# A cross-attention decoder layer: order of the weighting and projection pieces on TensorE, and two small broadcasts

**Profile.** One profiled execution on the slowest core, in us unless ns is written; L12 is line 12 of the kernel. 1 busy time (PEld: TensorE's weight loads), 2 busy tenths in 40 slices (PEclk: granted clock), 3 DMA queues, 4 the chain that ended last, 5 costly groups with the idle time before them and its releaser, 6 DMA issues.

```text
span 753.7 us, 28515 instructions
## 1 busy us (share of the span) xinstructions
PE 700.8 (93%) x11278; PEld 544.7 (72%) x11279; DVE 551.5 (73%) x1204; ACT 515.7 (68%) x734; POOL 219.4 (29%) x278
## 2 busy tenths in 40 slices
PE   3786789999999999999999999999999999998777
PEld 1563477777777777777777778777777777786456
DVE  6777688877777777777777777777777777763653
ACT  1343457777777777777777777777777777767687
POOL 4111333333333333333333333333333333330000
PEclk9876899999999999999999999999999999999999
DMA  7202887788888888888888888888888888750001
GB/s 153 51 0 75 195 185 170 175 174 191 193 193 196 190 195 191 196 190 193 193 193 192 194 191 195 190 192 186 197 188 194 186 195 196 168 138 9 1 13 37
DMA packets 106725, 119.81 MB, mean 159 GB/s; under 512 B 31264, under 2 KB 84288, under 8 KB 106688
## 3 DMA queue, kind: packets, MB, share of 16 engines
q1 hardware_dynamic: 106688, 119.29, 70.6%
HBM read 90.11 MB, written 29.16 MB: 158 GB/s over the span
## 4 chain that ended last, share of the span: by engine, by line
PE 84%; DVE 6%; ACT 4%; issue 2%; DMA 2%; POOL 1%; SPq 0%; DVEq 0%; ACTq 0%; POOLq 0%
PE psS L818 22%; PE psV L745 22%; PE psA L731 11%; PE psA L717 11%; PE psA L709 6%; PE psM L845 2%; ACT hT L582 2%; PE psM L772 1%; PE psS L885 1%; PE psS L911 1%; PE psM L765 1%; DMA qhl_scratch<-qhl 1%; DMA bo_r<-in_L_xattn_bo_dram 1%; DVE qe L1238 1%; DVE stat L1331 1%
## 5 line engine op out<-in xcount | busy, mean ns | idle before, releaser
L546 ACT ACTIVATE probs<-psS 125x896 f32<-125x896 f32 x384 | 349.1, 920 | 163.3 <-PE psS L818 160.8
L467 POOL COPY stack<-mb 57x750 int32<-57x750 int32 x256 | 202.8, 847 | 396.6 <-DVE mb L1227 371.1
L818 PE MATMUL psS<-qs,stack 121*128 121x112 bf16 x3072 | 212.2, 214 | 5.4 <-ACT probs L546 2.6
L818 PEld LDWEIGHTS psS<-qs,stack 121*128 121x128 bf16 x3072 | 167.5, 98 | 41.3 <-issue 33.1
L745 PE MATMUL psV<-probs,vt 125*32 125x112 f32 x6144 | 188.8, 263 | 1.4 <-issue 1.2
L745 PEld LDWEIGHTS psV<-probs,vt 125*32 125x32 f32 x6144 | 141.7, 110 | 61.5 <-issue 38.5
L731 PE MATMUL psA<-wvT,ctxT 128*125 128x128 f32 x768 | 105.7, 280 | 1.1 <-DVE vt L1279 0.5
L717 PE MATMUL psA<-ctxT,wkT 128*128 128x500 f32 x192 | 102.3, 616 | 3.8 <-DVE khl L1268 3.4
L731 PEld LDWEIGHTS psA<-wvT,ctxT 128*125 128x125 f32 x768 | 91.5, 188 | 2.5 <-DVE khl L1268 1.4
L1215 DVE TENSOR_SCALAR_CACHE_REDUCE m<-mask_in 57x1500 bf16<-57x1500 int32 x32 | 54.8, 1712 | 39.8 <-issue 39.7
L1279 DVE COPY vt<-psA 125x512 f32<-125x512 f32 x96 | 63.2, 685 | 16.4 <-PE psA L731 15.8
(11 more groups left out here) (196 smaller groups left out, 550.1 us busy)
## 6 DMA issues: line engine op xcount, KB each, us to landing
stack<-khl_scratch SPq DMA_DIRECT2D x64, 750.0 KB, 9.7
khl_scratch<-khl SPq DMA_DIRECT2D x32, 750.0 KB, 3.7
cin<-in_ctx_dram SPq DMA_DIRECT2D x32, 672.0 KB
mask_in<-in_mask_BxSxS_ik_dram SPq DMA_DIRECT2D x32, 281.2 KB
qhl_scratch<-qhl SPq DMA_DIRECT2D x32, 112.0 KB, 7.1
qs<-qhl_scratch SPq DMA_DIRECT2D x64, 56.0 KB, 2.0
cin<-in_ctx_dram SPq DMA_DIRECT2D x32, 78.0 KB
mask_in<-in_mask_BxSxS_ik_dram SPq DMA_DIRECT2D x32, 46.9 KB
```

Of the source, the lines that this page charges most:

```text
L467: nc.gpsimd.tensor_copy(stack[CROW:ROWS, s.par(1), g * S2:(g + 1) * S2].bitcast(I32), mb[CROW:ROWS, :].bitcast(I32)).then_inc(rep_done, 1)
L546: nc.scalar.activation(probs[:, t % 4, :].rearrange("p (h n) -> p h n", h=2), psS[0:KP, 2 * (t % 2):2 * (t % 2) + 2, 0:G * GQ // 2], ACT.E ...
L818: last = nc.tensor.matmul(psS[:, 2 * (t % 2) + g // 4, (g % 4) * GQ:(g % 4 + 1) * GQ], keys_of(s.u, g, t), qs[0:ROWS, s.u, g, :], start=Tr ...
```

**Starting point.**

- median of 3 runs: 759.08 us (754.92 to 761.5)
- profiled execution: 755.78 us
- its span in the trace: 753.7 us
- mean granted TensorE clock: 0.973 of full speed
- TensorE matmul / weight load busy: 700.8 us (93%) / 544.7 us (72%)
- VectorE / ScalarE / GpSimd busy: 551.5 us (73%) / 515.7 us (68%) / 219.4 us (29%)
- bytes moved: 119.81 MB, 159 GB/s over the span

**Reference program.**

```python
x = x + self_attention(layernorm(x))            # causal, inner size 64
# cross attention, for each batch
Q, K, V = (proj(a, W, bias) for (a, W, bias) in ((layernorm(x), Wq, bq), (ctx, Wk, bk), (ctx, Wv, bv)))
scores = einsum('bhqd,bhkd->bhqk', Q, K) / sqrt(8)
scores = where(mask == 0, -1e9, scores)         # mask: (32, 56, 1500)
o = einsum('bhqk,bhkd->bhqd', softmax(scores), V)
x = x + (o.transpose(0, 2, 1, 3).reshape(b, -1, 128) @ Wo.T + bo)
# feed-forward, inner size 512, weights rounded to -1, 0 and 1, gelu and a layernorm between
x = x + ffn(layernorm(x))
```

**Modification.**

- The weighting runs over three tiles at a time, after tiles 1, 4, 7 and 10, where it ran over two, after every odd tile; `probs` has six buffers and had four.
- The transposes are at tiles 0, 1 and 3 (before: 0, 1, 2), the key projections at 4 to 6 (before: 3 to 5), the value projections at 7 to 9 (before: 6 to 8).
- The flag broadcast at tile 2 is a bf16 matmul over all 128 partitions, with zeros in the rows that hold no flag; it was an f32 matmul over 57.
- The matmul with `sel_den` is gone. VectorE spreads the denominators with a `stream_shuffle` within each 32 partitions, then takes the reciprocal as before. The constants for `sel_den` are gone from the start.
- To make room, some buffers of self attention and of the feed-forward part lie in `stack`.

The diff, cut to its core:

```diff
@@ -177,14 +167,15 @@
         stack = sb("stack", [128, 2, G * S2 + PAD], BF16)
         qs = sb("qs", [128, 2, G, GQ], BF16)
         vt = sb("vt", [KP, 2, KT, G, 32])
-        probs = sb("probs", [KP, 4, G * GQ])
+        probs = sb("probs", [KP, 6, G * GQ])
         mask_in = sb("mask_in", [128, S2], I32)
         m01 = sb("m01", [128, S2], BF16)
         mb = sb("mb", [128, S2], BF16)
         all_keys = sb("all_keys", [128, 1])
         masked = sb("masked", [128, 1])
         some = sb("some", [128, 1])
-        some_d = sb("some_d", [128, S])
+        some_d = sb("some_d", [128, S], BF16)
+        ones_b = sb("ones_b", [128, 128], BF16)
         qz = sb("qz", [D, S])
         qe = sb("qe", [D, 2, S])
         qhl = sb("qhl", [D, 2, 2, 2 * S], BF16)
...
@@ -199,13 +190,22 @@
         nmaxT = sb("nmaxT", [G, GQ], BF16)
         even = sb("even", [D, 2, S])
         own = sb("own", [D, 2, S])
+        den = sb("den", [D, 2, S])
         rec = sb("rec", [D, 2, S])
         oT = sb("oT", [D, 2, 2 * S])
         hid = stack[:, :, :].rearrange("p a n -> p (a n)")[:, 0:2 * NP * F].bitcast(F32).rearrange(
             "p (n f) -> p n f", f=F)
-        hn = sb("hn", [TOK, 2, F])
-        hT = sb("hT", [D, 2, FC, TOK])
+
+        flat = stack[:, :, :].rearrange("p a n -> p (a n)")
+        h0, h1, h2 = 2 * NP * F, 2 * NP * F + 4 * F, 2 * NP * F + 4 * F + 4 * FC * TOK
+        w1 = 4 * QUAD * TOK
+        q1T = flat[0:E1, 0:w1].bitcast(F32).rearrange("p (u n) -> p u n", u=2)
+        k1T = flat[0:E1, w1:2 * w1].bitcast(F32).rearrange("p (u n) -> p u n", u=2)
+        v1 = flat[0:TOK, 2 * w1:2 * w1 + 4 * QUAD * E1].bitcast(F32).rearrange("p (u k e) -> p u k e", u=2, k=QUAD)
+        hn = flat[0:TOK, h0:h1].bitcast(F32).rearrange("p (k f) -> p k f", k=2)
+        hT = flat[:, h1:h2].bitcast(F32).rearrange("p (k c n) -> p k c n", k=2, c=FC)
+        qcol_i = flat[:, h2:h2 + 4 * G * S].bitcast(I32).rearrange("p (g h q) -> p g h q", g=G, h=2)
         psS = ps("psS", [128, 4, 512])
         psA = ps("psA", [128, 2, 512])
...
@@ -294,7 +295,7 @@
             return stack[0:ROWS, u, g * S2 + t * KP:g * S2 + t * KP + 128]
-        N_W1, N_W, N_B, N_POOL = 3, 6, 10, 10
+        N_W1, N_W, N_B, N_POOL = 3, 6, 10, 12
         N_EARLY, N_CONST = 5, 7
...
@@ -327,7 +328,13 @@
         SOME_AT = 2
+        SUM_OF = [GR + DK * ((p // DK) % 2) for p in range(32)]
+
+
         FLAG_AT = 8
+
+
+        TURNED, KEYED, VALUED = {0: 0, 1: 1, 3: 2}, {4: 0, 5: 1, 6: 2}, {7: 0, 8: 1, 9: 2}
         block = es.enter_context(nc.Block())
...
@@ -436,6 +443,8 @@
                 lambda: nc.gpsimd.memset(vt[:, :, :, :, GR:32], 1.0),
                 lambda: nc.gpsimd.memset(stack[:, :, G * S2:], 0.0),
                 lambda: nc.gpsimd.memset(mask_in[CROW:CROW + 1, :], 0),
+                lambda: nc.gpsimd.memset(some_d[:, :], 0.0),
+                lambda: nc.gpsimd.memset(ones_b[:, :], 1.0),
             )):
                 if n:
                     pool.wait_ge(pool_c, n)
...
@@ -542,18 +551,18 @@
                     if s.has(0):
                         act.wait_ge(sc_done, KT * b + t + 1)
-                        at_least(act, pv_done, KT * b + t - 3)
+                        at_least(act, pv_done, KT * b + t - 5)
                         nc.scalar.activation(
-                            probs[:, t % 4, :].rearrange("p (h n) -> p h n", h=2),
+                            probs[:, t % 6, :].rearrange("p (h n) -> p h n", h=2),
                             psS[0:KP, 2 * (t % 2):2 * (t % 2) + 2, 0:G * GQ // 2], ACT.Exp).then_inc(exp_done, 1)
-                    if s.has(2) and t < NJ:
-                        j = t
+                    if s.has(2) and t in TURNED:
+                        j = TURNED[t]
                         act.wait_ge(tr_done, NJ * (b + 2) + j + 1)
                         at_least(act, vp_done, NJ * (b + 1))
                         nc.scalar.copy(ctxT[:, s.u, j * JW:(j + 1) * JW], psA[:, j % 2, 0:JW]).then_inc(ctxT_ev, 1)
-                    elif s.has(2) and t < 2 * NJ:
-                        j = t - NJ
+                    elif s.has(2) and t in KEYED:
+                        j = KEYED[t]
                         act.wait_ge(kp_done, NJ * (b + 2) + j + 1)
                         if j == 0:
...
@@ -696,8 +705,8 @@
             def piece(s, t):
                 b = s.b
-                j = t % NJ
-                if t < NJ and s.has(2):
+                if t in TURNED and s.has(2):
+                    j = TURNED[t]
                     if j == 0:
                         pe.wait_ge(ctx_ld[s.u], 32 * (s.half(2) + 1))
...
@@ -709,14 +718,16 @@
                         last = nc.tensor.transpose(psA[:, j % 2, n * KP:(n + 1) * KP], cin[:, s.u, TPB * j + n, :],
                                                    ident[0:KP, 0:KP])
                     last.then_inc(tr_done, 1)
-                elif NJ <= t < 2 * NJ and s.has(2):
+                elif t in KEYED and s.has(2):
+                    j = KEYED[t]
                     pe.wait_ge(ctxT_ev, NJ * (b + 2) + min(j + 2, NJ))
                     if j == 2:
                         pe.wait_ge(klo_ev, NJ * (b + 2) + 1)
                     nc.tensor.matmul(psA[:, (j + 1) % 2, 0:JW], wkT[:, :], ctxT[:, s.u, j * JW:(j + 1) * JW],
                                      start=True, stop=True).then_inc(kp_done, 1)
-                elif 2 * NJ <= t < 3 * NJ and s.has(1):
+                elif t in VALUED and s.has(1):
+                    j = VALUED[t]
                     if j < 2:
                         if s.has(2):
...
@@ -743,31 +754,21 @@
                     for j in range(4):
                         g = 4 * a + j
                         last = nc.tensor.matmul(psV[32 * j:32 * j + 32, a * GQ:(a + 1) * GQ], vt[:, s.par(k), t, g, :],
-                                                probs[:, t % 4, g * GQ:(g + 1) * GQ],
+                                                probs[:, t % 6, g * GQ:(g + 1) * GQ],
                                                 start=(t == 0 and a == 0), stop=(t == KT - 1), skip_group_check=True)
                 last.then_inc(pv_done, 1)
-            def weigh_two(s, k, t):
-
-                weigh(s, k, t)
-                weigh(s, k, t + 1)
-
-            def denominators(s):
-
-
-                pe.wait_ge(raw_ready, s.b)
-                if s.has(0):
-                    pe.wait_ge(nmax_ready, s.b + 1)
+            def weigh_run(s, k, t):
+
+                for n in range(3):
+                    weigh(s, k, t + n)
+
+            def project_out(s):
+
+                pe.wait_ge(o_ready, s.b)
                 if s.has(1):
                     pe.wait_ge(qe_c, 3 * s.b + 4)
-                at_least(pe, x3_ready, s.half(-1))
-                nc.tensor.matmul(psM[:, 0:GQ], sel_den[:, 0, :], own[:, :, :].rearrange("p a q -> p (a q)"),
-                                 start=True, stop=True).then_inc(den_done, 1)
-
-            def project_out(s):
-
-                pe.wait_ge(o_ready, s.b)
                 for a in range(2):
                     last = nc.tensor.matmul(psM[0:TOK, 0:D], oT[:, a, :], woT[:, a, :], start=(a == 0), stop=(a == 1))
                 last.then_inc(y2_done, 1)
...
@@ -826,11 +827,9 @@
                     if t == KT - 1 and s.has(1):
                         maxima(s)
                     if t == 1 and s.has(-1):
-                        weigh_two(s, -1, KT - 2)
-                    elif t > 1 and t % 2 and s.has(0):
-                        weigh_two(s, 0, t - 3)
-                    if t == 4 and s.has(-1):
-                        denominators(s)
+                        weigh_run(s, -1, KT - 3)
+                    elif t > 1 and t % 3 == 1 and s.has(0):
+                        weigh_run(s, 0, t - 4)
                     if t == 7 and s.u == 0 and s.has(-1):
                         project_out(s)
                     if t == SOME_AT and s.has(1):
...
@@ -842,8 +841,8 @@
                             pe.wait_ge(nmax_ready, b + 1)
                         if s is steps[2]:
                             pe.wait_ge(tern_ev, 1)
-                        nc.tensor.matmul(psM[:, 0:S], ones[CROW:ROWS, :], some_d[CROW:ROWS, :], start=True, stop=True).then_inc(some_bc, 1)
-                    if s is FIRST and t == 6:
+                        nc.tensor.matmul(psM[:, 0:S], ones_b[:, :], some_d[:, :], start=True, stop=True).then_inc(some_bc, 1)
+                    if s is FIRST and t == 7:
                         queries_half(1)
                     if s is steps[2] and t == 1:
...
@@ -872,8 +871,7 @@
             pe_calm = pe.alloc_register("pe_calm")
             run_steps(pe, step)
             end = Step(B // 2, 0, B)
-            weigh_two(end, -1, KT - 2)
-            denominators(end)
+            weigh_run(end, -1, KT - 3)
             def hidden(n):
...
@@ -1181,15 +1165,20 @@
                 parts = psV[:, 0:2 * GQ].rearrange("p (a h q) -> p a h q", a=2, h=2)
```

(31 more changed lines are left out.)

**Outcome.** Faster: a run takes 0.57% less time than it did.

The changed kernel takes 755.61 us (median of 20 runs, 751.86 to 760.49) against 760.05 us (median of 20 runs of the kernel before, 754.92 to 765.48). The ratio is 0.9943 with a 95% interval of 0.9918 to 0.9968: faster by 4.4 us, where 21 were forecast. The profiled execution took 754.43 us, with a span of 752.4 us and a mean granted clock of 0.969.

A forecast was written before the change was run, and what follows sets the result against it. TensorE, busy 93% of the span, was the limit: of 1.1 us a step saved, 0.6 would remain, 32 x 0.6 = 19 us, plus 1 to 2 us at the start: 759 - 21 = 738 us, range 720 to 752.

The forecast's parts named there:

- TensorE's savings: TensorE's queue, per step: 0.54 us from two fewer weighting runs, 0.35 from the bf16 flag, 0.2 from the denominator matmul; together 1.1.
- VectorE ahead of the value projection: After the third key matmul: TensorE reaches the values some 0.5 us before VectorE has the second low half of the keys ready.
- 0.6 us a step remains: Per step: of 1.1 us saved on TensorE, about 0.6 us of gain is left, 32 x 0.6 = 19 us in all.
- the transfers as the second loss: Stack load to next stack load: a 19.35 us loop of queued transfers, slack perhaps 0.5 to 1 us, caps the step's gain.
- not twice lost: VectorE's wait and the transfer loop each leave about 0.6 us of gain a step, the same 0.6 us, so their losses overlap.

**Why the prediction was wrong.**

The prediction was 738 us: 1.1 us a step saved on TensorE (a step is one batch of cross attention, 32 in all), 0.5 us of it lost again, 0.6 us a step (19 us) to remain. Measured were 755.6 us against 760.1 us.

- **The main cause.** The change took 0.97 us of work a step from TensorE and the step stayed at 19 us (19.01 before, 18.98 after), because VectorE and ScalarE, which were close behind TensorE, now make it wait. In a step with the output projection (every second one), 0.51 us was given back between the flag matmul and the first value projection, where VectorE's queue ends last, and 0.54 us between there and the next flag: 0.33 where the scores wait for the exponential of the tile two before, and 0.21 in the value projection that starts out of the first wait. Taking work away shows both. With VectorE's key maximum cut from 500 to 125 columns the changed kernel took 745.3 us (0.979 of the kernel before), and both kinds of step got shorter by 0.3 to 0.4 us. With the exponential cut to half its columns it took 739.0 us in one run, and the steps with the output projection fell from 19.17 to 18.50 us. With both cut, six of ten such steps took 18.03 to 18.15 us, the 18.11 us that TensorE's own work adds up to.
- **TensorE's savings: right.** 1.1 us was predicted for two fewer runs, the bf16 flag and the missing denominator matmul; the pieces of the chain give 0.44, 0.32 and 0.21.
- **VectorE ahead of the value projection: the wait was foreseen, its reason only in part.** About 0.5 us was predicted and 0.51 measured, and the shuffle was rightly counted in VectorE's queue. But the wait was blamed on the new order of the pieces, with no weighting run ahead of the value projection; that the size agrees is partly luck. With runs of two, the old order and the cheap flag the step was still 18.91 us, on VectorE's chain. VectorE was busy 89% of that part of the step before the change, so there was little room for TensorE to gain. With runs of three and the old order the kernel took 769.1 us, 0.8% more than the kernel before beside it, and the wait there grew: the new order helps. Of the 0.51 us, up to 0.27 can be the shuffle, which the change moved onto VectorE; no run took the shuffle out alone.
- **The failed step: "0.6 us a step remains" put the exponential at nothing.** Before, a weighed pair of tiles always stood between the scores of a tile and those two tiles later, long enough for ScalarE's 0.92 us. With runs of three there are two places a step with only one tile of scores and one transpose between (0.40 + 0.44 us). The scores have two buffers in PSUM, so TensorE waits there; the six `probs` buffers don't help. The first place lies inside VectorE's stretch. The second costs 0.33 us, in the steps with the output projection. Halving the exponential gave those steps 0.67 us and the others nothing.
- **Left open: the other steps.** TensorE's work there would leave 17.76 us and they took 18.79. They too wait for VectorE at the value projection. Behind that, the exponential is not in their chain; instead TensorE stands still for 0.41 us (0.15 before) where the loop of two steps starts over, for a reason that the profile doesn't name. Even with both cuts they took 18.06 us at the least.
- **The other failed step: the transfers as the second loss.** The loop from one load of the keys into `stack` to the next was read as 19.35 us with 0.5 to 1 us of slack, from a single step, and it was made to overlap with the other loss ("not twice lost"). Before, that load waited for the store of the keys (7.5 us in 11 waits from 200 to 640 us). In the changed kernel it waits for TensorE's scores instead, 48.4 us in 22 waits over the same stretch, 2.2 us each, so the transfers were not the second loss. With both cuts it is 7.4 us in 7 waits, so the slack is not 2 us at every step length. The two losses that were real add, and left nothing of the step.
- **What did get faster.** The two profiles differ by 1.3 us, the medians by 4.4. The profile after is ahead by 4.3 us at the first flag (76.3 against 80.6 us), 2.5 us at the last and 1.3 us at the end; so in these two what was gained comes from ahead of the first step. The constants for the denominator matmul are gone there. The six other kernels without them reached the first flag between 76.5 and 79.3 us, all ahead of 80.6, but in single profiles in which the granted clock of the start differs (0.68 to 0.83 from 20 to 80 us in the two). How much of the 4 us is the constants stays open.

**What to carry to other kernels.**

Read the busy share of every engine in the stretch that the change shortens, between the two events that tie the engines together, not over the span: an engine at 73% of the span was at 89% there, and a gain on the busiest engine is capped by the slack of the next. When work is gathered into longer runs, ask what each piece between two runs was hiding; here the weighting hid the exponential, with two score buffers. Take the period from the mean of many steps: one interval of 19.35 us made a queue look like a limit that it wasn't. And look at each kind of step by itself: here the exponential held one of two kinds, which the mean hides.

**What the runs showed of the hardware.**

The small products of the queries on VectorE (128x56, f32) take 0.25 us at the least and 0.84 us in the median (L1238), and those in the chain overlap GpSimd's copies of 0.85 us each (L467). A product of the same shape with a second tensor (L1234) takes 0.21 us throughout.

```profile
L1238 DVE TENSOR_SCALAR qe<-qz,head_of x46: 251/842/904, 214.9 to 633.0; 128x56 f32<-128x56 f32 x46
L1234 DVE TENSOR_TENSOR qz<-qT,psM x23: 211/214/214, 214.6 to 632.4; 128x56 f32<-128x56 f32 x23
```

The Trainium skill says, under Perfetto Trace Analysis, Optimizing Scalar/DVE Operations, that GpSimd and VectorE share an SBUF read port which a VectorE operation on two ports holds alone. These rows would fit an operation that waits for a copy to end; no run here took the copies away, so it is not shown.
